# Products of 128 columns issued as four 32-column products, in a convolution attention, additive attention and expert kernel

### What does this kernel compute?

```python
# layer 0, on the group-normed x: softmax attention over all 4096 positions
score = softmax(einsum('nci,ncj->nij', e1, e2), axis=2)      # 64 channels
x = x + einsum('nij,ncj->nci', score, asm)                   # 128 channels
# layer 1, on layer-normed tokens: causal additive attention, in two sequence halves
tt = tanh(f[:, :, None, :] + g[:, None, :, :] + b1)          # 16 hidden units
e = exp(einsum('bija,a->bij', tt, w2) + b2) * strictly_lower
t = t + einsum('bij,bjh->bih', e / (e.sum(-1) + 1e-10), x_normed)
# then: top-8 tokens per each of 64 experts, pooled, a two-layer expert, scattered back
```

### What was edited?

`PV`, `C`, `F2a` and `FAa` issue each product with 128 x 128 weights as four products with 128 x 32 weights, whose outputs are four groups of 32 partitions of the same bank, as `TR` does. In the scheduler a change of tiling (none, 32 columns, 64 rows) is counted as 0.16 us for all stages, in place of 0.09 us for entering or leaving `TR` alone, and the estimated spans of the product stages are set anew; so the order of stages on all engines changes.

```diff
@@ -77,6 +77,8 @@
             "Ea": "Ea", "Ev": "Ev", "M1": "M1", "g1": "g2", "g3": "g3", "g4": "g4", "g11": "g11"}
     FREE = {v: k for k, v in FILL.items()}
     HOP = 0.12
+    TILED = {"TR": 1, "C": 1, "PV": 1, "F2a": 1, "FAa": 1, "QK": 2, "M": 2}
+    DRAIN = 0.16
 
     def __init__(self):
         self.stages, self.ring = {}, {}
@@ -111,7 +113,7 @@
         ready = {me: 0.0 for me in self.stages}
         clock = {e: 0.0 for e in self.taken}
         open_at, holds = {x: 0.0 for x in range(8)}, {}
-        in_bank, turned = {}, False
+        in_bank, tiling = {}, 0
         count = 0
         while count < len(self.stages):
             best = None
@@ -143,9 +145,9 @@
                 holds[key] = bank
                 self.bank[key], self.prior[key] = bank, in_bank.get(bank)
                 in_bank[bank] = key
-            if e == "PE" and (key[0] == "TR") != turned:
-                turned = not turned
-                span += 0.09
+            if e == "PE" and self.TILED.get(key[0], 0) != tiling:
+                tiling = self.TILED.get(key[0], 0)
+                span += self.DRAIN
             clock[e] = at + span
             end = at + span + late
             if e == "DVE" and key[0] in self.FREE:
@@ -244,7 +246,7 @@
                 behind = [prior_t, prior_tr]
                 if g == 0 and t == x.ts[0]:
                     behind += [("DVE", "C", x.before[u], u) for u in x.ts if x.before[u] is not None]
-                prior_tr = put("PE", "TR", (R, t), 0.02 + 0.89 * w, behind, 2)
+                prior_tr = put("PE", "TR", (R, t), 0.01 + 0.86 * w, behind, 2)
     for i, (n, t) in enumerate(es):
         x = blocks[n]
         w = (CHUNK - x.off(t)) / CHUNK
@@ -255,7 +257,7 @@
         done = [prior_e]
         if t == x.diag:
             done.append(put("DVE", "K", (n, t), 0.3, [prior_e], 0))
-        put("PE", "C", (n, t), 0.07 + 0.88 * w, done, 3)
+        put("PE", "C", (n, t), 0.02 + 0.86 * w, done, 3)
         behind = [("PE", "C", n, t)]
         if x.before[t] is not None:
             behind.append(("DVE", "C", x.before[t], t))
@@ -280,7 +282,7 @@
                     pr = (i - 2) // NCH, (i - 2) // PER % 2, (i - 2) % PER
                 put("SP", "la", a, 0.1, [("SP", "sf", b, PER * s + t), ("SP", "la") + old if i else None,
                                          ("SP", "sa") + pr if i >= 2 else None], 2, 3.0)
-                put("PE", "FAa", a, 0.9, [("POOL", "D", n, t), ("DVE", "FAd") + old if i else None,
+                put("PE", "FAa", a, 0.87, [("POOL", "D", n, t), ("DVE", "FAd") + old if i else None,
                                           ("DVE", "M1", b + 1, 0) if s == 1 and b + 1 < BATCH else None], 3, ring=[7])
                 put("DVE", "FAa", a, 0.7, [("PE", "FAa") + a], 3)
                 put("DVE", "FAb", a, 1.75, [("DVE", "FAa") + a], 5)
@@ -331,7 +333,7 @@
                 behind = [("PE", "QK", P - 1), ("DVE", "SM", P - 1)] if P else []
                 if p == 0 and c == 0:
                     behind += [("PE", "M", b, 0), ("DVE", "M", b, NPAIR - 1 if b else 0)]
-                put("PE", "QK", (P,), 1.1, behind, 2.5)
+                put("PE", "QK", (P,), 0.9, behind, 2.5)
                 behind = [("PE", "QK", P), ("DVE", "SM", P - 1) if P else None, ("SP", "bc", b, c) if p == 0 else None]
                 if P >= NPB:
                     behind += [("PE", "PV", P - NPB), ("POOL", "PS", P - NPB)]
@@ -348,7 +350,7 @@
                     behind.append(("PE", "PV", P - 1))
                 if p == 0 and cc:
                     behind.append(("DVE", "F1", (cc - 1) // NCH, (cc - 1) % NCH))
-                put("PE", "PV", (P,), 1.9, behind, 5)
+                put("PE", "PV", (P,), 1.73, behind, 5)
             a = (b, c)
             old = ((cc - 1) // NCH, (cc - 1) % NCH)
             s = c // PER
@@ -358,7 +360,7 @@
             put("SP", "bc", a, 0.1, behind, 0, 2.5)
             residual_load(("F3", b, c))
             put("DVE", "F1", a, 0.7, [("PE", "PV", cc * PPC + PPC - 1), ("DVE", "F3") + old if cc else None], 2)
-            put("PE", "F2a", a, 0.9, [("POOL", "PS", cc * PPC + PPC - 1), ("DVE", "F3") + old if cc else None], 3, ring=ring)
+            put("PE", "F2a", a, 0.87, [("POOL", "PS", cc * PPC + PPC - 1), ("DVE", "F3") + old if cc else None], 3, ring=ring)
             put("DVE", "F2a", a, 1.75, [("PE", "F2a") + a, ("DVE", "F1") + a], 4)
             put("DVE", "F2b", a, 1.75, [("DVE", "F2a") + a], 4)
             put("DVE", "F3", a, 1.4, [("DVE", "F2b") + a, ("SP", "ln", "F3") + a], 4)
@@ -403,7 +405,7 @@
                 prior = put("DVE", kind, (b, ch), span, [("PE", kind, b, ch), prior], 4)
         for m in range(NPAIR):
             behind = [("DVE", "Ev", b, NCH - 1)] + max_free(b) if m == 0 else [("PE", "M", b, m - 1)]
-            put("PE", "M", (b, m), 1.0, behind + [("DVE", "M", b, m - 2) if m >= 2 else None], 4)
+            put("PE", "M", (b, m), 0.9, behind + [("DVE", "M", b, m - 2) if m >= 2 else None], 4)
             put("DVE", "M", (b, m), 1.18, [("PE", "M", b, m), ("DVE", "M", b, m - 1) if m else None], 4)
         for i in range(parts(b)):
             put("DVE", "M0", (b, i), 0.3, [("DVE", "M", b, NPAIR // parts(b) * (i + 1) - 1)], 3)
@@ -935,6 +937,13 @@
             pe.wait_ge(s_const, 16)
             pe.wait_ge(s_ones, 2)
 
+            def columns(y, w, z, start=True, stop=True):
+
+                for j in range(4):
+                    h = slice(32 * j, 32 * j + 32)
+                    last = mm(y[h, :], w[:, h], z, start=start, stop=stop, skip_group_check=True)
+                return last
+
             def TR(R, t):
                 blk, g = blocks[R // 4], R % 4
                 if R == 0 and t == 0:
@@ -958,8 +967,7 @@
                 else:
                     pe.wait_ge(s_ex, e + 1)
                 off = blk.off(t)
-                mm(PS[:, t, off:CHUNK], xt(blk.b, blk.jb), EB[:, e % NEB, off:CHUNK], start=True, stop=True,
-                   skip_group_check=True).then_inc(s_cx, 1)
+                columns(PS[:, t, off:CHUNK], xt(blk.b, blk.jb), EB[:, e % NEB, off:CHUNK]).then_inc(s_cx, 1)
 
             def QK(P):
                 cc, p = P // PPC, P % PPC
@@ -982,20 +990,20 @@
 
                     pe.wait_ge(s_pvc, cc)
                 for u in range(2):
-                    last = mm(PVB, VT[:, 2 * p + u, :], PROBS[P % NPB][:, u, :], start=(p == 0 and u == 0),
-                              stop=(p == PPC - 1 and u == 1))
+                    last = columns(PVB, VT[:, 2 * p + u, :], PROBS[P % NPB][:, u, :], start=(p == 0 and u == 0),
+                                   stop=(p == PPC - 1 and u == 1))
                 last.then_inc(s_pv, 1)
 
             def F2a(b, c):
                 cc = NCH * b + c
                 y = fill_waits(pe, ("F2a", b, c))
                 pe.wait_ge(s_ps, PPC * (cc + 1))
-                mm(y, ONES[:, :], SA[:, cc % 2, :], start=True, stop=True).then_inc(s_ww, 1)
+                columns(y, ONES[:, :], SA[:, cc % 2, :]).then_inc(s_ww, 1)
 
             def FAa(b, s, t):
                 y = fill_waits(pe, ("FAa", b, s, t))
                 pe.wait_ge(s_ds, at["ds", (end_block(b, s, t), t)])
-                mm(y, ONES[:, :], DS[:, CHUNK * t:CHUNK * t + CHUNK], start=True, stop=True).then_inc(s_ww, 1)
+                columns(y, ONES[:, :], DS[:, CHUNK * t:CHUNK * t + CHUNK]).then_inc(s_ww, 1)
 
             def transposes(y, src):
                 for u in range(PER):
```

### What does the profiler show before the change?

One profiled execution on the slowest core, in us unless ns is written; L12 is line 12 of the kernel. 1 busy time (PEld: TensorE's weight loads), 2 busy tenths in 40 slices (PEclk: granted clock), 3 DMA queues, 4 the chain that ended last, 5 costly groups with the idle time before them and its releaser, 6 DMA issues.

```text
span 5658.8 us, 71567 instructions
## 1 busy us (share of the span) xinstructions
PE 5035.2 (89%) x28567; PEld 1711.3 (30%) x28567; DVE 2657.0 (47%) x3558; ACT 4926.4 (87%) x4186; POOL 2007.0 (35%) x1643
## 2 busy tenths in 40 slices
PE   6999989999999978999999988999999987666657
PEld 2333332223333323223333333222333332111113
DVE  8854465543444466553453556553444464000142
ACT  0139989999999989999979989999988989999960
POOL 1375531135555521114565531114555541111110
PEclk8999999999999999999999999999999999888987
DMA  0000000000000010000000010000000010000028
GB/s 30 12 17 6 12 31 1 1 8 8 14 14 10 14 42 8 1 1 14 11 23 5 16 42 8 1 1 10 14 17 10 8 49 12 1 1 1 6 106 293
DMA packets 39418, 123.99 MB, mean 22 GB/s; under 512 B 4464, under 2 KB 5424, under 8 KB 31984
## 3 DMA queue, kind: packets, MB, share of 16 engines
q1 hardware_dynamic: 38272, 119.03, 6.3%
q10 hardware_dynamic: 816, 0.39, 0.0%
HBM read 89.85 MB, written 29.56 MB: 21 GB/s over the span
## 4 chain that ended last, share of the span: by engine, by line
ACT 56%; PE 28%; DVE 7%; issue 7%; POOL 1%; DMA 1%; ACTq 0%; DVEq 0%; SPq 0%; POOLq 0%
ACT tanh_slots L894 49%; PE ps L950 8%; PE ps L985 7%; PE ps L974 4%; ACT exp_scores L906 3%; ACT _tokens_second_and_probs L911 3%; PE ps L1064 2%; PE ps L961 2%; ACT probs_third L911 1%; PE ps L1025 1%; PE ps L1111 1%; DVE _tokens_second_and_probs L1373 1%; DVE row_max_parts L1349 1%; DVE e_and_minus_max L1336 1%; PE ps L1002 0%
## 5 line engine op out<-in xcount | busy, mean ns | idle before, releaser
L894 ACT ACTIVATE tanh_slots<-query_part,key_part 128x2048 f32<-128x2048 f32 (+41 forms) x3072 | 4157.4, 1445 | 76.9 <-PE ps L950 66.4
L950 PE MATMUL ps<-tanh_slots,packed 128*32 128x512 f32 (+2 forms) x18432 | 2062.9, 584 | 353.9 <-ACT tanh_slots L894 341.6
L849 POOL TENSOR_TENSOR context_and_exp_sums<-context_and_exp_sums,exp_scores 128x512 f32<-128x512 f32 (+3 forms) x544 | 635.4, 1188 | 1884.3 <-ACT exp_scores L906 1546.6
L950 PEld LDWEIGHTS ps<-tanh_slots,packed 128*32 128x32 f32 x18432 | 538.5, 113 | 1777.0 <-ACT tanh_slots L894 911.6
L1349 DVE TENSOR_REDUCE row_max_parts<-ps 128x1 f32<-128x1024 f32 x512 | 607.1, 1220 | 361.9 <-PE ps L1064 348.2
L1373 DVE TENSOR_TENSOR _tokens_second_and_probs<-ps,e_and_minus_max 128x1024 f32<-128x1024 f32 x342 | 417.3, 1220 | 719.9 <-PE ps L985 359.2
L863 POOL TENSOR_TENSOR conv_prob_sums<-conv_prob_sums,_tokens_second_and_probs 128x512 f32<-128x512 f32 x320 | 409.5, 1280 | 776.8 <-ACT _tokens_second_and_probs L911 774.2
L1209 DVE TENSOR_TENSOR context_and_exp_sums<-context_and_exp_sums,ps 128x512 f32<-128x512 f32 (+3 forms) x544 | 343.4, 638 | 684.1 <-PE ps L961 680.5
L985 PE MATMUL ps<-_tokens_second_and_probs,asm_tokens 128*128 128x512 f32 x1368 | 660.9, 608 | 1.8 <-ACT _tokens_second_and_probs L911 1.8
L1064 PE MATMUL ps<-e_and_minus_max,e_twice 64*128 64x512 f32 x2048 | 535.6, 625 | 62.8 <-DVE row_max_parts L1349 53.7
L974 PE MATMUL ps<-e_twice,e_and_minus_max 64*128 64x512 f32 x2048 | 576.0, 639 | 8.5 <-DVE _tokens_second_and_probs L1373 4.8
(11 more groups left out here) (163 smaller groups left out, 2791.4 us busy)
## 6 DMA issues: line engine op xcount, KB each, us to landing
y_scratch<-residual_chunks SPq DMA_DIRECT2D x64, 256.0 KB, 2.0
tanh_slots<-in_wg SPq DMA_DIRECT2D x16, 1024.0 KB, 10.8
residual_chunks<-y_scratch SPq DMA_DIRECT2D x63, 256.0 KB, 2.8
residual_chunks<-in_x SPq DMA_DIRECT2D x32, 256.0 KB, 2.8
e_and_minus_max<-p_scratch SPq DMA_DIRECT2D x32, 256.0 KB, 3.3
query_part<-in_x SPq DMA_DIRECT2D x4, 1024.0 KB, 5.1
normed_tokens_first<-in_x SPq DMA_DIRECT2D x4, 1024.0 KB, 7.2
p_scratch<-e_twice SPq DMA_DIRECT2D x4, 1024.0 KB, 6.8
```

Source lines behind the costliest of these rows:

```text
L849: pool.tensor_tensor(dst, dst, src, ALU.add).then_inc(s_ds, 1)
L894: nc.scalar.activation(S[:, 4 * (R % 2) + k, q:SUP], F[:, SUP * blk.s + q:SUP * blk.s + SUP], ACT.Tanh, bias=keypart(blk.b, kg, kg + 1)).t ...
L950: last = mm(PS[32 * k:32 * k + 32, t, off:CHUNK], w2k[:, g, :], S[:, 4 * (R % 2) + k, CHUNK * t + off:CHUNK * t + CHUNK], start=(g == 0), ...
```

### How long did it take before?

| | |
|---|---|
| time, median of 3 | 5655.11 us (5650.78 to 5661.93) |
| span of the profiled execution | 5658.8 us |
| TensorE busy | 5035.2 us (89%), 28567 products |
| ScalarE busy | 4926.4 us (87%) |
| VectorE, GpSimd busy | 2657.0 us (47%), 2007.0 us (35%) |
| chain that ended last | ACT 56%, PE 28%, DVE 7%, issue 7% |
| `TR` products, 128 x 32 weights | 18432, 2062.9 us |
| `PV` products, 128 x 128 weights | 2048, 660.9 + 329.6 us |
| `C` products, 128 x 128 weights of 512 columns | 960, 355.8 + 110.8 us |
| ScalarE `EX` waiting for `SM` | 219.1 us and 102.2 us, and 122.2 us once at the start |

### What was predicted before the run?

ScalarE and TensorE share the work, and the end moves only as ScalarE's idle time shrinks. TensorE is relieved of some 130 us, of which 45 plus about 5 in the opening show: 5655 - 50 = 5605 us, range 5555 to 5655.

### What happened to the run time?

About level: a run takes 0.27% less time than it did.

The changed kernel takes 5643.73 us (median; 5630.07 to 5649.31) against 5656.19 us for the kernel before in the same runs: a ratio of 0.9973 (95% interval 0.9962 to 0.9983), 10 to 21 us faster. The forecast was 50 us.

What follows compares the result with a forecast made beforehand.

Steps and rivals of the forecast that it cites:

- The price of a product: On TensorE, a context product falls by about 0.07 us from 0.96, a pair of probability products from 1.92 to 1.85.
- The term of the PV pairs: Pairs of probability products on TensorE fall from 1.92 to 1.85 us; 512 pairs give 36 us.
- The term of the contexts: Context products on TensorE fall by about 0.07 us each; 576 of them give 39 us.
- The term of changes of tiling: Score sets and contexts following each other or a PV save 400 to 500 changes at 0.13 us, 50 to 65 us.
- The share that shows: Of some 130 us relief on TensorE only part shows: 45 us of ScalarE's 215 idle, about 5 in the opening.
- The opening: Stretch before 410 us, much of it TensorE-bound: 64 pairs at 0.07 us on the path, about 5 us gained.
- The way to the other side: New order makes ScalarE wait in about 200 places at 0.35 us: 70 us lost, about 5675 us; slower 0.12.

### Why was the prediction wrong?

The direction was right and the size was not: 50 us forecast, 10 to 21 measured (5643.73 against 5656.19 us). Main cause: the four-column products give less than was forecast. Put alone into the old order they relieve TensorE of 51 us (busy 5035 to 4984), where 130 were forecast, and make the kernel 15 us faster (5640.97). The new order adds nothing to that on balance: with both the kernel takes 5643.73 us. On its own, with the old products, the new order makes the kernel 53 us slower (5708.21). It packs more layer 0 steps into the second halves (93 in place of 73), and there the old products take 12 us longer a half than the new ones (940 against 928); and it puts the gate's pooled products among the short last rows of the first halves, where ScalarE waits behind them.

*The price of a product failed.* The forecast took the new form as the cheaper one: a context (`C`) falling by 0.07 us from 0.96, a PV pair from 1.92 to 1.85. The traces of the kernel before and of the one with the new products alone show one price for both forms (medians at a granted clock of 1.00, where nothing waits). A full product of 512 columns takes 0.859 us from its start to the next start where the products on both sides are full as well, and a split one takes 0.859 where both sides have 32 columns; a PV pair takes 1.717 us in either kernel. All that differs is the change of tiling. A full product takes 0.10 us more behind another tiling and 0.09 more ahead of one; a product of 32 columns 0.02 more behind another tiling and 0.11 more ahead of one; a QK pair 1.06 us between other tilings and 0.86 between `M` pairs, which have its tiling. The Trainium skill, "TensorEngine Tiling (Array Packing)", section Key Properties, says that a change of tiling mode drains TensorE; the trace agrees in that every change has its price. By these prices the new form gains only where a change of tiling goes away or becomes cheaper; there are 2032 changes before, 1683 with the new form in the same order.

*The term of the PV pairs* came out, partly by luck. Adding up over the whole trace the time from each product's start to the next start (or to its own end, if that comes first), PV falls from 954 to 918 us in the old order: 36, as forecast. The 1.92 us were read as a pair between a QK and a score set; the line before it in the trace shows that the pair stood between two score sets:

```profile
4216.01 0.64 PE L950 MATMUL ps<-tanh_slots,packed 128*32 128x256 f32 x8
```

Such a pair falls by 0.20 us, one between two QKs by 0.06, one between a QK and a score set by 0.17, one between contexts not at all, and one between a product that stays full and a QK takes 0.04 us more. Their mean, 0.07, is the forecast's figure.

*The term of the contexts failed*: 39 us forecast, 11 measured in the same sum (500 to 489). The 3.84 us for four contexts were read as four prices. They held a change of tiling at either end and a wait: ScalarE makes two exps, then a tanh of 2 us, then two more, and the third context waits for its exp. Of the 576 contexts 333 stand behind another context, where the old form had nothing to lose. With the new products a group of four takes 3.90 us, because the wait grows.

*The term of changes of tiling failed*: 50 to 65 us forecast, 11 measured in the score sets' share of the sum (2022 to 2011). The number of changes was right: 489 between score sets and the products that were split go away, 400 to 500 had been estimated (the total falls by less, as the split products now differ from the neighbours that stay full). The price was not. The 0.13 us that the forecast put on each is what a run of score sets pays at both ends, 0.02 behind another tiling and 0.11 ahead of one, and 333 of the 489 are of the first kind. What the other product paid at such a change stood already in the terms of PV and the contexts, so it was counted twice. With the prices measured, 333 times 0.024 and 156 times 0.113 make an estimated 26 us at most.

*The share that shows*, 50 of 130, was a guess; with the new products alone it was 15 of 51. Where TensorE is the limit, in the last rows of the second halves, a step of QK and PV fell only from 2.97 to 2.91 us, and ScalarE's loss of 36 to 38 us per image stayed.

*The opening*, forecast at 5 us, came as 5.2 (439.0 to 433.8), by luck: the products alone left it at 438.5.

*The way to the other side*, a new order that makes ScalarE wait 70 us more in 200 scattered places, did not come in that form. Between the first and the last tanh ScalarE is idle 174 us in the changed kernel, 191 with the new products in the old order and 204 before; in image 1's second half the new order takes 24 us off its idle time, and in the first half it adds 12. The 17 us gained over the new products alone do not reach the end, because ScalarE's busy time is 17 us longer with the same instructions (4927.6 to 4944.3); why, was not looked into. A good part of the loss that the order does bring sits at the end of the first halves. Holding the gate's transposes back to the next half, by one edge in the scheduler, gives 5593.12 us, 51 us less than the changed kernel. Leaving out 30 of 32 pooled products per image is worth 39 us in the new order and 11 in the old one, so their place costs about 28 us (an estimate, good to some 17 by the intervals of the four times; by the lengths of the first halves it is 22). The other 23 us of the edge come from steps that it moves as well, or from the transposes, which was not separated.

How much of the loss is the clock's is open. In the changed kernel TensorE stood at a granted clock of 0.50 (1.2 GHz) from 2026 to 2074 us, and its busy time at that level rose from 296 to 431 us over the trace; half of the difference, an estimated 67 us, is taken from its relief (a group of pooled products took 3.61 us at 0.50 and 1.92 at 1.00, in the run with products of zero ahead of the score sets). But in the kernel with the edge the clock is at 0.50 from 2031 to 2065 us, and in the last 32 us of that half ScalarE is idle 8.5 us in place of 17.8.

### What carries over to other kernels?

When a change alters both a price and an order that is laid out from prices, measure each alone: here one was worth 15 us, the other minus 53, and the pair hid a further 51 us that a single edge set free. A group's time divided by its count is a price only if nothing inside the group waits and if its ends cost nothing; look for what the other engine does between its members, and compare products with the same neighbours before one form is called cheaper. Work of no urgency (here the gate's pooled products) belongs beside the longest stages of the limiting engine, and a scheduler that takes whatever is ready will not put it there by itself.

### What was not expected of the hardware?

The granted clock stayed at 0.50 from 2040 to 2060 us in the changed kernel though TensorE's busy time was 10.00 of 10 us in both windows, with groups of 64-column pooled products and short score sets; it had fallen in rows where TensorE worked 4.3 to 7.7 us of 10. Four 32-column float32 products of 512 columns behind one another take 0.859 us, and so does one full product between full ones: with four times the instructions the split form costs no more, and by itself it gains nothing. A change of tiling has a price that depends on where it leads: from 32 columns to a full product 0.11 + 0.10 us, from a full product to 32 columns 0.09 + 0.02.
